# One block for projection, routing and shared expert, and a second low-rank term in five products

**Profile.** One profiled execution on the slowest core, in us unless ns is written; L12 is line 12 of the kernel. 1 busy time (PEld: TensorE's weight loads), 2 busy tenths in 40 slices (PEclk: granted clock), 3 DMA queues, 4 the chain that ended last, 5 costly groups with the idle time before them and its releaser, 6 DMA issues.

```text
span 1373.6 us, 25369 instructions
## 1 busy us (share of the span) xinstructions
PE 1294.1 (94%) x6528; PEld 881.8 (64%) x6528; DVE 943.5 (69%) x2301; ACT 698.8 (51%) x1187; POOL 743.9 (54%) x787
## 2 busy tenths in 40 slices
PE   6996999589999999999999999999999999989997
PEld 5785888256666666666666666666666666656664
DVE  6884777556766677677667766776677767656655
ACT  4554555155545555555455555554555455544452
POOL 1433222256665555655566566655655566657773
PEclk9998999699999999999999999999999999999999
DMA  5886222333323332332233333323323332334442
GB/s 184 265 242 194 65 77 63 86 83 96 88 83 100 99 96 90 103 99 88 81 99 101 97 97 95 96 89 98 99 81 97 99 100 86 99 98 133 160 153 94
DMA packets 109482, 149.59 MB, mean 109 GB/s; under 512 B 18912, under 2 KB 56928, under 8 KB 108192
## 3 DMA queue, kind: packets, MB, share of 16 engines
q1 hardware_dynamic: 109344, 148.00, 35.8%
HBM read 109.40 MB, written 38.14 MB: 107 GB/s over the span
## 4 chain that ended last, share of the span: by engine, by line
PE 65%; DVE 4%; issue 4%; ACT 4%; DMA 2%; SPq 1%; POOL 1%; DVEq 0%; ACTq 0%; POOLq 0%
PE expert_gu L1483 8%; PE expert_gu L84 6%; PE expert_gu L86 5%; PE expert_gu L85 5%; PE y_ps L1559 5%; PE score_ps L1540 5%; PE low_ps L84 4%; PE low_ps L86 4%; PE low_ps L85 4%; PE expert_out L84 4%; PE expert_out L86 4%; PE expert_out L85 4%; PE max_ps L1525 3%; PE y_ps L1525 2%; DMA piece_raw<-r_scr 1%
## 5 line engine op out<-in xcount | busy, mean ns | idle before, releaser
L1439 POOL TENSOR_TENSOR h<-h,scalar_rep 128x512 f32<-128x512 f32 (+1 forms) x128 | 165.4, 1292 | 366.1 <-DVE h L1198 308.1
L1306 ACT ACTIVATE prob<-score_ps 128x512 f32<-128x512 f32 x256 | 152.9, 597 | 335.0 <-PE score_ps L1540 333.1
L1130 DVE CUSTOM_DVE_ANT_0 max_ps<-max_ps,causal_bf 128x384 f32<-128x384 f32 (+3 forms) x357 | 169.6, 475 | 116.3 <-PE max_ps L1525 114.5
L84 PE MATMUL expert_gu<-x_hi,expert_w 128*128 128x512 f32 x384 | 187.3, 488 | 2.7 <-issue 2.7
L1382 POOL TENSOR_TENSOR eh_lo<-h,eh_hi 128x512 fp32r<-128x512 f32 (+1 forms) x128 | 161.4, 1282 | 16.4 <-ACT eh_hi L1255 13.3
L86 PE MATMUL expert_gu<-x_hi,expert_w 128*128 128x512 f32 x384 | 152.1, 396 | 0.0
L85 PE MATMUL expert_gu<-x_lo,expert_w 128*128 128x512 f32 x384 | 151.9, 396 | 0.0
L1540 PE MATMUL score_ps<-q_stack,k_stack 99*128 99x512 bf16 (+3 forms) x512 | 124.2, 303 | 7.2 <-ACT prob L1309 2.7
L1525 PE MATMUL max_ps<-k_stack,q_stack 96*128 96x384 bf16 (+3 forms) x357 | 108.8, 305 | 14.3 <-DVE row_max L1130 12.8
L84 PE MATMUL expert_out<-eh_hi,expert_w 128*128 128x512 f32 x256 | 111.6, 436 | 8.0 <-DVE eh_lo L1089 7.3
L1525 PEld LDWEIGHTS max_ps<-k_stack,q_stack 96*128 96x128 bf16 x357 | 34.7, 97 | 121.9 <-DVE row_max L1130 62.7
(11 more groups left out here) (209 smaller groups left out, 3194.0 us busy)
## 6 DMA issues: line engine op xcount, KB each, us to landing
soft_rep<-sw_scr SPq DMA_DIRECT2D x128, 128.0 KB
scalar_rep<-sw_scr SPq DMA_DIRECT2D x64, 256.0 KB, 3.5
qk_scr<-qk_split SPq DMA_DIRECT2D x64, 192.0 KB, 3.1
v_scr<-v_tok SPq DMA_DIRECT2D x8, 1024.0 KB, 4.0
v_stack<-v_scr SPq DMA_DIRECT2D x32, 256.0 KB, 3.2
y_scr<-low SPq DMA_DIRECT2D x32, 256.0 KB, 2.1
q_stack<-qk_scr SPq DMA_DIRECT2D x64, 96.0 KB
k_stack<-qk_scr SPq DMA_DIRECT2D x64, 96.0 KB
```

Of the source, the lines that this page charges most:

```text
L84: nc.tensor.matmul(out, w_hi, x_hi, start=start, stop=False)
L1130: nc.vector.tensor_tensor_reduce(out=bank[:, 0:wd], in0=bank[:, 0:wd], in1=g["causal_bf"][:, TT - wd:TT], scale=1.0, scalar=NEG, op0=ALU.a ...
L1306: nc.scalar.activation(o, s_ps[:], ACT.Exp, scale=SCALE).then_inc(exped, 1)
L1439: nc.gpsimd.tensor_tensor(h[c][rows], h[c][rows], srep[rows], ALU.mult).then_inc(scaled, 1)
```

**Old kernel.**

| | before |
|---|---|
| median time | 1374.2 us |
| profiled execution: its time, its span | 1375.37 us, 1373.6 us |
| PE busy | 1294.1 us (94%) |
| DVE busy | 943.5 us (69%) |
| ACT busy | 698.8 us (51%) |
| POOL busy | 743.9 us (54%) |
| chain that ended last | PE 65%, DVE 4%, issue 4%, ACT 4% |

**Computes.**

```python
xn = _layernorm(x)
x = x + attention(xn) + ffn(xn)

def ffn(x):                                       # 8 experts (F), 64 router entries (E), I = 176
    scores = softmax(x @ gate_weight.T)
    topk_w, topk_idx = top_k(scores, 6)
    flat = w_dense[:, inv_mapping]                # tokens x F x 8
    scalar = flat.sum(-1)
    soft = softmax(where(flat == 0, -1e9, flat))
    # every expert, on every token
    xe = x + w @ muW.T
    gate = silu(_fused_linear(xe, gW, gqa, gqb, gs, w))
    up = _fused_linear(xe, uW, uqa, uqb, us, w)
    out = _fused_linear(gate * up, dW, dqa, dqb, ds, w)
    y = sum over experts of out * scalar
    sh = silu(x @ sh_gate_W.T) * (x @ sh_up_W.T) @ sh_down_W.T
    return y + sh

def _fused_linear(x, W, qa, qb, scale, w):
    a = einsum('th,krh->tkr', x, qa)              # low rank: 8 x 8 = 64 rows
    b = einsum('tkr,khr->tkh', a, qb)
    return x @ W.T + scale[None, :] * einsum('tkh,tk->th', b, w)
```

**Patch.** Projection, routing and shared expert run in one block. Routing runs one tile ahead of the shared expert; the first tile's routing is done in the projection's last tile. The first expert's weights are fetched, rounded and split between the tiles of the shared expert, its low-rank stack is made behind tile 0, and the 16 first row maxima are made in the last shared tile. The last store of the routing weights moves into the expert block, and the first step's operands are fetched ahead of it. Buffers are laid out again for this.

```diff
+def project_and_share(nc, a, g, p, r, banks, sem):
+    def behind_first():                       # SyncE
+        for s in range(2):
+            sp.wait_ge(qkv_kept[s], QKV_ALL)
+        ...
+        fetch_scales(sp, a, g, 0, SECOND)
+        fetch_piece(sp, a, g, 0, 2)
+        fetch_piece(sp, a, g, 0, 3)
...
+    def first_dense(dve):                     # VectorE, in the projection's last tile
+        dve.wait_ge(g["x_turned"], B)
+        softmax_b(dve, 0)
+        for j in range(SH_PARTS):
+            ...
+            nc.vector.tensor_tensor(sg_lo[:, cols], raw_gates[:, cols], sg_hi[:, cols].bitcast(F32), ALU.subtract)
...
+        def tile(t, s, first, last):          # VectorE, shared expert
+            if not last:
+                softmax_a(dve, t + 1)
+            experts_a(t)
+            if last:
+                maxima(0, 1, 2)
+            gate(t, s, 0)
+            ...
+            if first:
+                finish_cat(nc, dve, g, 0, w0, turn_bank)
...
+        def tile(t, s, first, last):          # ScalarE, shared expert
+            ...
+            if first:
+                for slot in range(2):
+                    act.wait_ge(qkv_kept[slot], QKV_ALL)
+                for piece in range(2):
+                    round_piece(nc, act, g, 0, w0, piece)
+                round_cat(nc, act, g, 0, w0, turn_bank)
...
+        def tile(t, s, first, last):          # TensorE, shared expert
+            if not first:
+                gates(t, s, 0, False, (0, 1, 2) if last else None)
+                down(t - 1, 1)
+                if last:
+                    rows(3)
+                ...
+            if not last:
+                if first:
+                    pe.wait_ge(g["cat_ready"], 1)
+                turn_dense(t + 1)
+                down(t, 0, first)
+                turn_soft(t, False)
+                pick_entries(t + 1)
+            else:
+                rows(12, 13)
+                ...
...
+    run_sync, run_vector, run_gpsimd, run_scalar, run_tensor = project(nc, a, g, p, banks, sem)
+    with nc.Block() as block:
+        ...
+        @block.tensor
+        def _(pe):
+            run_tensor(pe)
+            share_tensor(pe)
```

In the expert block the head goes away:

```diff
-                pe.wait_ge(aux_in, 16)
-                stack(0)
-                for k in range(NBLOCK):
-                    if k % 8 == 0:
-                        pe.wait_ge(qk_in[0][k // 8], NLOAD)
-                    row_scores(0, 0, k, (ma_ps, s_ps)[k % 2], 2)
                 walk(pe, step)
...
-                for p in range(NP):
-                    if p == 2:
-                        scale_second(0)
-                    else:
-                        split_piece(0, 0, p)
                 walk(pool, step)
...
-                load_weights(0, 2)
-                sp.wait_ge(zeroed, 1)
+                g["keep"](sp, B - 1, 1)
                 load_v(0, 0)
```

```diff
                     for c, rows in HALVES:
                         pool.wait_ge(h_rounded, 2 * n + c + 1)
+                        if c == 1:
+                            pool.wait_ge(h_ready, 3 * n + 1)
+                            nc.gpsimd.tensor_tensor(h_hi[c][IRP:IRP + IR], h[c][rows], h_hi[c][rows].bitcast(F32), ALU.subtract).then_inc(h_ready, 1)
+                            pool.wait_ge(h_ready, 3 * n + 2)
                         nc.gpsimd.tensor_tensor(h_lo[c][rows], h[c][rows], h_hi[c][rows].bitcast(F32), ALU.subtract).then_inc(h_ready, 1)
...
                 def low_rank2(n, ws, weights_out):
-                    pe.wait_ge(h_ready, 2 * n + 2)
+                    pe.wait_ge(h_ready, 3 * n + 2)
                     pe.wait_ge(weighted, weights_out)
-                    for c in range(2):
-                        last = three_passes(nc, low_ps[:], w[ws][:, WDS(c, 0)], w[ws][:, lo(WDS(c, 0))], h_hi[c][:], h_lo[c][:], c == 0, c == 1)
-                    last.then_inc(low2_done, 1)
+                    three_passes(nc, low_ps[:], w[ws][:, WDS(0, 0)], w[ws][:, lo(WDS(0, 0))], h_hi[0][:], h_lo[0][:], True, False)
+
+                    nc.tensor.matmul(low_ps[:], w[ws][:, WDS(1, 0)], h_hi[1][:], start=False, stop=False)
+                    nc.tensor.matmul(low_ps[:], w[ws][:, lo(WDS(1, 0))], h_hi[1][:], start=False, stop=True).then_inc(low2_done, 1)
...
-        ROUND_AT = [(), (0, 1), (), (), (2, 3), (), (4,), ()]
+        ROUND_AT = {(2, "x2b"): (0, 1), (4, "x2b"): (2, 3), (6, "O0"): (4,)}
```

More of the change, by code:

```diff
@@ new lines, with lo, clear_rows, stack @@
+PER_SLOT = [(NP + 1) // 2, NP // 2]
+def lo(sl):
+    shift = WE + (P if sl.start >= WX else 0)
+    return slice(sl.start + shift, sl.stop + shift)
+def clear_rows(nc, w):
+    nc.gpsimd.memset(w[0:96, SL:SL + P].bitcast(F32), 0.0)
+    return nc.gpsimd.memset(w[0:64, SL + 4 * P:SL + 5 * P].bitcast(F32), 0.0)
+def stack(nc, pe, g, f, bank):
+    for c in range(KC):
+        pe.wait_ge(g["raw_in"][c], 16 * (PER_SLOT[c] * f + 1))
+        last = nc.tensor.matmul(bank, g["aux"][:, c * P:(c + 1) * P], g["raw"][c][:], start=(c == 0), stop=(c == KC - 1))
+    last.then_inc(g["cat_mm"], 1)
@@ new lines, in round_piece, with round_cat @@
+def round_piece(nc, act, g, f, w, p):
+    if p in (2, 4):
+        act.wait_ge(g["piece_scaled"], 2 * f + p // 2)
+    else:
+        act.wait_ge(g["raw_in"][p % 2], 16 * (PER_SLOT[p % 2] * f + p // 2 + 1))
+    cols = PIECES[p]
+    nc.scalar.activation(w[:, cols], g["raw"][p % 2][:, 0:cols.stop - cols.start], ACT.Copy).then_inc(g["piece_rounded"], 1)
+def round_cat(nc, act, g, f, w, bank):
+    act.wait_ge(g["cat_mm"], f + 1)
+    for rows, dst, src in CAT_PARTS:
+        last = nc.scalar.activation(w[rows, dst], bank[rows, src], ACT.Copy)
+    last.then_inc(g["cat_rounded"], 1)
@@ new lines, in finish_cat, with split_second @@
+def finish_cat(nc, dve, g, f, w, bank):
+    dve.wait_ge(g["cat_rounded"], f + 1)
+    for rows, dst, src in CAT_PARTS:
+        v = w[rows, dst]
+        last = nc.vector.scalar_tensor_tensor(v, v.bitcast(F32), g["cat_sign"][rows, 0:1], bank[rows, src], ALU.mult, ALU.add)
+    last.then_inc(g["cat_ready"], 1)
+def split_second(nc, dve, g, f, w, rows):
+    dve.wait_ge(g["piece_rounded"], NP * f + 3)
+    src, dst = (0, 1) if rows == GATE else (2, 3)
+    v = nc.vector.tensor_tensor(w[rows, SL + dst * P:SL + (dst + 2) * P], g["raw"][0][rows, src * P:(src + 2) * P],
+                                w[rows, WX + src * P:WX + (src + 2) * P].bitcast(F32), ALU.subtract)
+    if rows == UP:
+        v.then_inc(g["piece_split"], 1)
@@ new lines, in split_piece, with row_block, row_scores @@
+def split_piece(nc, pool, g, f, w, p):
+    cols = PIECES[p]
+    pool.wait_ge(g["piece_rounded"], NP * f + p + 1)
+    nc.gpsimd.tensor_tensor(w[:, lo(cols)], g["raw"][p % 2][:, 0:cols.stop - cols.start],
+                            w[:, cols].bitcast(F32), ALU.subtract).then_inc(g["piece_split"], 1)
+NBLOCK = HQ * BLK
+BLOCK_OF = [0, 1, 4, 5, 2, 3, 6, 7]
+def row_block(k):
+    return k - k % 8 + BLOCK_OF[k % 8]
+def row_scores(nc, g, slot, k, bank):
+    hd, blk = row_block(k) // BLK, row_block(k) % BLK
+    nc.tensor.matmul(bank[:, 0:(blk + 1) * P], g["q_st"][slot][0:KS, hd, blk * P:(blk + 1) * P],
+                     g["k_st"][slot][0:KS, hd, 0:(blk + 1) * P], start=True, stop=True).then_inc(g["row_scored"], 1)
@@ L119, in project, with skip, place_project @@
+SH_PARTS = 3
+N1, N2 = 9, 8
+QKV = 9 * 16
+QKV_ALL = QKV * (B // 2 + 1)
+CAND = E + 8
+ENTRY_SIZE = 8
+def skip(nc, ctx, name, columns):
+    if columns:
+        ctx.enter_context(nc.sbuf_tensor(name, [P, columns], F32))
+W0_SIZE, KEPT = WALL, HQ * BLK + 4 * TT
+SHARED_FROM = W0_SIZE + KEPT + KC * BLK * C
+def place_project(nc, g):
+    p = {}
     with ExitStack() as ctx:
         sb = lambda n, s, d: ctx.enter_context(nc.sbuf_tensor(n, s, d))
-        psum = lambda n, s, d: ctx.enter_context(nc.psum_tensor(n, s, d))
@@ L122, in project @@
[L122 to L139, removed]
@@ new lines, in place_project @@
+        qs1, vt1 = sb("qk_split1", [P, 4, 3, TT], BF16), sb("v_tok1", [P, BLK, H, 32], F32)
+        p["lgt"] = sb("logits_t", [E, TT], F32)
+        p["vf"] = [sb(f"v_f{c}", [P, TT], F32) for c in range(2)]
+        p["stat"] = [sb(f"stat{s}", [P, BLK, 6], F32) for s in range(2)]
+        p["mv"] = [sb(f"mv{s}", [P, BLK, 2], F32) for s in range(2)]
+        p["std"] = [sb(f"std{s}", [P, BLK], F32) for s in range(2)]
+        p["rstd"] = [sb(f"rstd{s}", [P, BLK], F32) for s in range(2)]
+        skip(nc, ctx, "kept_in_project", W0_SIZE + KEPT - (12 * TT // 2 + BLK * H * 32 + 3 * TT + 2 * (BLK * 6 + BLK * 4)))
@@ new lines, in place_project, with place_route @@
+        p["xin"] = [sb(f"xin{s}", [P, BLK, C], F32) for s in range(2)]
+        g["sg_hi"], g["sg_lo"] = sb("sg_hi", [P, SG], F32R), sb("sg_lo", [P, SG], F32R)
+        g["logits"], g["entry"] = sb("logits", [P, NBLK, E], F32), sb("entry", [P, 1], F32)
+        p["pw_hi"], p["pw_lo"] = sb("pw_hi", [P, PW], F32R), sb("pw_lo", [P, PW], F32R)
```

(71 more changed lines are left out.)

1292 lines of the change are left out of this document (665 added, 627 removed).

**Effect.** Run time went down by 0.8%.

The changed kernel takes 1364.8 us (median of four runs, 1363.3 to 1365.5) beside 1375.6 us for the kernel before on the same chip: ratio 0.992, with a 95% interval of 0.9906 to 0.9934. It is faster, by 10.7 us. The forecast was 36 us, and the time lies above the forecast range.

The account below looks back on a forecast made before the run. TensorE, busy 94% of the span, was taken to bound the kernel nearly everywhere. First seam 5, second seam 18, steps 14, less 1 in the last expert, made 36 us, hence 1338 us, with 1326 to 1350 us for 8 cases in 10.

Parts of the forecast that it names:

- The first seam: Between projection and routing, TensorE stands still for 9.6 us; first products fill it, 4 us given back, about 5 us gained.
- I give back 4 us: Shared expert's tile 0 now holds the low-rank stack and waits for the last q, k and v stores: 4 us lost.
- The second seam: From the end of shared expert and routing to the first expert product: 25 us before, about 18 us gained.
- perhaps 3 us at full clock: Cost forecast for the 16 row maxima once they stand inside the last shared tile.
- the block boundary: Idle stretch ahead of the first expert product, forecast to cost some 4 us after the change.
- The steps: 64 expert steps: one product of six goes, products 0.23 us apart, 14.7 us in all, of which 14 us kept.
- GpSimd has idle time to spare: Expert steps: GpSimd idles about 5.7 us a step before scaling h, against one more operation of about 1.28 us.
- The last expert: Steps of the last expert, where GpSimd is tighter: its added operation may give back 1 us.
- The warning that the added operation might cost 82 us: GpSimd's operation on the loop from h to next step: 64 times 1.28 us, giving 1419 us; slower had chance 0.03.

**Why the prediction was wrong.**

**The main cause.** The change was forecast to bring 36 us and brought 10.7 us. The largest part of the difference is a hole of 11.4 us in TensorE in the shared expert's tile 1, with 4.9 us at half clock behind it: the stretch from tile 0's last gate product (VectorE's multiplication of the silu with the up half) to tile 1's became 14.4 us longer. SyncE issues its transfers in program order and put two pieces of the first expert's weights behind 24 fetches of q and k, which took it 13.9 us, and six further transfers, which took 3.6 us. ScalarE, VectorE and GpSimd each had the work on these pieces next in their programs, and stood 10 to 13 us with tile 1's work behind it. Issuing the pieces 7.5 us earlier, in SyncE's program alone, made the kernel 1351.7 us from 1364.8 us, with 2.45 us of the hole left and the first expert step 10.3 us earlier. Leaving the issues as late as they were and moving all three engines' work on the pieces ahead of the last tile made it 1352.7 us; it closed the hole (tile 2 began 11.9 us earlier), but the moved work cost 5.6 us ahead of the last tile, and in the trace the expert steps began only 5.5 us earlier. Moving ScalarE's and VectorE's part without GpSimd's scaling made it 1360.1 us: TensorE then waited 7.9 us for GpSimd, and the expert steps began 2.0 us later than in the changed kernel. Two separate remedies thus remove the hole, and better order alone gives 10 us ahead of the steps; the rest of the 13 and 12 us in the medians lies behind the first product of the steps, where lengths also vary with the granted clock and between profiles.

The Trainium skill, page "Perfetto Trace Analysis", section "Tensor Engine Instruction (MATMUL, LD_WEIGHTS)", says that the queues of VectorE, ScalarE and GpSimd are "strict FIFO"; by that rule work that was ready had to stand behind a weight piece that was not, and the trace agrees: ScalarE's silu of tile 1 starts at 145.99 us, straight after the rounding of the two pieces.

**The first seam: forecast 5 us, measured 6.1 us.** The size came out, partly by luck. The 9.6 us in which TensorE stood still between projection and routing are gone, and 3.5 us net were given back where 4 us were allowed. TensorE's wait for the low-rank stack in tile 0 is 2.7 us of that. On the other side the kernel before ran nine products at half clock behind its standstill, 0.43 us apart in place of 0.23 us, and these about 1.9 us are saved too and stood in no term.

**The step that failed: "I give back 4 us" for tile 0, and nothing for the tiles behind it.** The prediction counted the preparation of the first expert's weights among what the old seam lost, and gave it no price where it stands now, between the tiles of the shared expert; there it cost 14.4 us in tile 1. It did not follow SyncE's program to see when the pieces are issued, nor ask what stands behind the preparation on each engine. The profile showed these engines 51 to 69% busy; idle time in a mean says nothing of an engine that waits in order.

**The second seam, from the shared expert's last tile to the first expert step: forecast 18 us, measured 13.7 us.** The term that was mis-sized is the row maxima of the attention in the last shared tile, "perhaps 3 us at full clock". Leaving them out moved the first product of the expert steps from 265.29 to 253.25 us, so they cost 12.0 us: TensorE waits 6.5 us for VectorE's maxima, whose banks it needs again, and runs two stretches at half clock behind the waits. VectorE takes them between gate products that themselves wait for TensorE. That is 9 us over the forecast, and the seam as a whole missed by 4.3 us only: the block boundary, for which 4 us were allowed, and the rest came out 4.7 us cheaper, which hides half of the error. TensorE's last wait ahead of the first expert step is 1.9 us.

**The steps: forecast 14 us in all 64, measured 10.1 us in the first 56.** One product of six falls away in each step: 56 times 0.23 us are 12.9 us, and most steps gained 0.20 to 0.35 us. Two terms were left out. The seventh step of an expert lost about 0.45 us, which it also does where the steps' part of the change is made alone on the kernel before (0.43 us), so that is part of the five-product form's own price. The sixth gained 0.80 us, but only 0.32 us where the steps' part is made alone and the rounding of the next expert's weights stays at its old places; that points to the moved rounding, which no run tried by itself. Besides, the very first step lost 1.1 us at a granted clock of 0.78 over its first 20 us, beside 0.84 before. So the 10.1 us stand near the forecast partly because these terms cancel. That GpSimd has idle time to spare held in these steps.

**The last expert: forecast a loss of 1 us against 1.8 us gained there, measured a loss of 6.0 us.** There GpSimd also normalises the attention's output, and ScalarE stands for it in order. With the waits around it the added operation took 1.58 us and not 1.28 us: from the first subtraction to the normalising it was 4.06 us in place of 2.48 us. ScalarE then waited first for GpSimd in six of seven steps where it had been four. With six products and no added operation in the last expert alone the stretch took 177.3 us in place of 182.8 us, and the kernel 1361.3 us in place of 1364.8 us. How much of it is this operation stays open: one step of that stretch differs by up to 5 us between profiles of kernels that are alike there, and without it the loss is 3.7 us. Six profiled kernels with the operation took 178.2 to 185.0 us for the stretch; the kernel before took 176.8 us.

The warning that the added operation might cost 82 us did not come true: with the steps' part of the change alone the kernel took 4.6 us less than before.

**What to carry to other kernels.**

Before work is moved "into idle time", follow three programs in order: when the issuing engine gets to the transfer it needs, when each engine gets to the work, and what of the main line stands behind it there. A late operand then stops everything behind it, on as many engines as wait for it, and moving one engine's share only moves the hole. When two kernels differ by a few microseconds, compare them place by place: a lower median can come from a step that has nothing to do with the edit. Where work is moved from a stretch that already waits into a tile that does not, price it by the waits it makes with the tile's own chain, and not by its products.

**What the runs showed of the hardware.**

- SyncE's issue time was the resource that ran short, and not bandwidth: the DMA engines were busy 0.58 of the stretch from 122.0 to 140.2 us. The 24 fetches of q and k took SyncE 13.9 us, 0.58 us each, while the two pieces landed about 5 us after their issue. The Trainium skill, page "DMA: Bandwidth & Descriptors", section "Issuing engines are not separate DMA queues", says that the sequencer time to start a transfer is "usually small relative to the DMA itself"; the trace agrees for one transfer, 0.58 us beside about 5 us, but 24 in a row on one engine made the delay that counted.
- GpSimd's subtraction on rows of 512 takes 1282 to 1288 ns on 48 partitions and 1288 ns on 128, so a partial tile saves nothing here.
- After TensorE had stood 11.4 us, its products started 0.43 us apart for about 5 us, then 0.23 us again. In the kernel with SyncE's order changed it stood 2.45 us, and the clock fell as well. Over the next 5 us its mean was 0.66, which by estimate costs about 1.7 us (5 times 0.34) on top of the wait. The length of the standstill alone does not tell: behind the 2.7 us in which TensorE waited for the low-rank stack in the changed kernel, the products ran on 0.23 us apart. The two rows are the wait and the 5 us behind it:

```profile
140.20:143.00 2.80, 0.35 (x2) 0.00 (x0) 2.58 (x6) 0.43 (x2) 2.74 (x3) 1.00 0.39 123
143.00:148.00 5.00, 5.00 (x16) 3.78 (x16) 4.42 (x19) 3.41 (x5) 2.25 (x4) 0.66 0.03 11
```

- The very first expert step took 12.2 to 16.2 us in eight profiles, 12.2 us with the clock at 1.00 over its first 20 us and 16.2 us at 0.78. What sets the clock there was not tried.
- The fifth step of the last expert took 20.5, 22.8, 20.3, 19.8, 23.5, 20.1, 24.7 and 20.3 us in eight profiles, in kernels whose programs there are alike but for the one operation. What sets it was not tried.
